# Feed-forward down product of a two-layer block: a 2x2 block product with seven block multiplications, its block sums on GpSimd, and the up products three steps ahead

## The diff under test

The down product of a step (512 rows x 256 hidden, times 256 hidden x 256) is taken as a product of 2x2 blocks. Seven products of blocks, 128 columns wide, take the place of eight; each is accumulated over the eight steps in its own 128-column region of PSUM, for each of two row tiles p. GpSimd forms the four sums of gelu blocks (`g_mix`), once per expert tile the four sums of weight blocks (`w2_mix`), and at the end of a block the outputs from the seven products (`y_mix`). The high and low parts now cover seven blocks of 256 columns and not four; the high part moves from VectorE to ScalarE (`g_high`), and VectorE keeps the low part (`g_low`). The scaling of the weights moves into the copies that make their high parts. The up products run three steps ahead (`LAG`), and the last block's end takes its row tiles in the pairs (0, 2) and (1, 3). Some small buffers are laid over others.

```diff
+    HB = IB // 2
+    HP = TB // 2
+    LAG = 3
+    PRODUCTS = ((1, 0), (5, 5), (2, 2), (3, 3), (4, 4), (6, 1), (0, 6))
...
-        zbuf = sb("zbuf", [P, 2, 2 * IB])
-        ebuf = sb("ebuf", [P, 2, 2 * IB])
-        ph = sb("ph", [P, 2, 2 * IB], F16)
-        pl = sb("pl", [P, 2, 2 * IB], F16)
+        xe = sb("xe", [P, 2, 8 * HB])
+        ph = sb("ph", [P, 2, 7 * HB], F16)
+        pl = sb("pl", [P, 2, 7 * HB], F16)
...
+        zbuf = xe[:, 0, :].rearrange("p (u c) -> p u c", u=2)
+        ebuf = xe[:, 1, :].rearrange("p (u c) -> p u c", u=2)
...
+        w1h, w1l = wview(0), wview(1)
+        w2h = vmat[:, 2 * n_w:2 * n_w + NQ * 7 * P].rearrange("p (q r) -> p q r", q=NQ)
+        w2l = xtTl[:, 0:NQ * 7 * P].rearrange("p (q r) -> p q r", q=NQ)
+        w2t = xtTh[:, :].bitcast(F32).rearrange("p (q r) -> p q r", q=NQ)
+        accm = xtTh[:, :].bitcast(F32)
...
+        def mreg(p, i):
+            return acc[:, 2 * p + i // 4, (i % 4) * P:(i % 4 + 1) * P]
+        def mcopy(i):
+            return accm[:, 0:HP * 7 * P].rearrange("p (a r) -> p a r", a=HP)[:, :, i * P:(i + 1) * P]
+        def slot(u, first, n=1):
+            return xe[:, u, first * HB:(first + n) * HB]
+        def ytile(h, dh):
+            return accs[:, HP * h:HP * h + HP, dh * P:(dh + 1) * P]
...
+            def w2_mix(q):
+                pool.wait_ge(w2_in[q], 16)
+                raw = w2f[:, q]
+                pool.tensor_tensor(w2t[:, q, 0:P], raw[:, 0, P:D], raw[:, 0, 0:P], ALU.subtract).then_inc(wchain, 1)
+                pool.tensor_tensor(w2t[:, q, P:2 * P], raw[:, 1, 0:P], raw[:, 0, 0:P], ALU.add).then_inc(wchain, 1)
+                pool.wait_ge(wchain, 3 * q + 1)
+                pool.tensor_tensor(w2t[:, q, 2 * P:3 * P], raw[:, 1, 0:P], w2t[:, q, 0:P], ALU.subtract).then_inc(wchain, 1)
+                pool.wait_ge(wchain, 3 * q + 3)
+                pool.tensor_tensor(w2t[:, q, 3 * P:4 * P], raw[:, 1, P:D], w2t[:, q, 2 * P:3 * P], ALU.subtract).then_inc(wt_ok, 1)
+            def g_mix(n, u):
+                pool.wait_ge(gelu_ok, 2 * n + 2)
+                pool.tensor_tensor(slot(u, 4, 2).rearrange("p (s c) -> p s c", s=2),
+                                   bass.AP(xe, u * 8 * HB + HB, [[16 * HB, P], [HB, 2], [1, HB]]),
+                                   bass.AP(xe, u * 8 * HB, [[16 * HB, P], [0, 2], [1, HB]]),
+                                   ALU.subtract).then_inc(schain, 1)
+                pool.wait_ge(schain, 2 * n + 1)
+                pool.tensor_tensor(slot(u, 6), slot(u, 2), slot(u, 4), ALU.add).then_inc(schain, 1)
+                pool.wait_ge(schain, 2 * n + 2)
+                pool.tensor_tensor(slot(u, 7), slot(u, 3), slot(u, 6), ALU.subtract).then_inc(s_ok, 1)
+            def y_mix(b, part):
+                if part == 0:
+                    pool.wait_ge(y_out, HP * (b + 1))
+                    if not isinstance(b, int) or b > 0:
+                        pool.wait_ge(fin_ok, b)
+                    pool.tensor_tensor(mcopy(1), mcopy(0), mcopy(1), ALU.add).then_inc(cchain, 1)
+                    pool.tensor_tensor(ytile(0, 1), mcopy(0), mcopy(2), ALU.add).then_inc(cchain, 1)
+                    pool.wait_ge(cchain, 4 * b + 2)
+                    pool.tensor_tensor(mcopy(0), mcopy(1), mcopy(3), ALU.add).then_inc(cchain, 1)
+                    pool.wait_ge(cchain, 4 * b + 3)
+                    pool.tensor_tensor(mcopy(1), mcopy(1), mcopy(4), ALU.subtract).then_inc(cchain, 1)
+                if part == 1:
+                    pool.tensor_tensor(ytile(0, 0), mcopy(0), mcopy(5), ALU.add).then_inc(yc_ok, 1)
+                    pool.wait_ge(cchain, 4 * b + 4)
+                    pool.tensor_tensor(ytile(1, 1), mcopy(1), mcopy(6), ALU.add).then_inc(yc_ok, 1)
+                    pool.tensor_tensor(ytile(1, 0), mcopy(1), mcopy(3), ALU.add).then_inc(yc_ok, 1)
+            pool.wait_ge(ht_ok, NB)
+            for q in range(3):
+                w2_mix(q)
+            for q in range(NQ):
+                g_mix(q, q % 2)
+                if q + 3 < NQ:
+                    w2_mix(q + 3)
+            with pool.Fori(1, NB) as b:
+                for q in range(NQ):
+                    g_mix(b * NQ + q, q % 2)
+                    if q in (3, 4):
+                        y_mix(b - 1, q - 3)
+                    if q == NQ - 1:
+                        power(PF + b - 1, 0)
+            for i, ts in enumerate(pairs):
                 part_power(PF + NB - 1 + i, 0, ts)
...
             def down(b, q, u, n, loaded=False, fresh=False):
                 pe.wait_ge(g_ok, n + 1)
                 if not loaded:
-                    pe.wait_ge(w2_hi, q + 1)
-                    pe.wait_ge(w2_lo, q + 1)
-                for t in range(TB):
+                    pe.wait_ge(w2_hi, 2 * q + 2)
+                    pe.wait_ge(w2_lo, 2 * q + 2)
+                for p in range(HP):
                     if q == 0 and not fresh:
-                        pe.wait_ge(y_out, TB * (b - 1) + t + 1)
-                    for s in range(2):
-                        c = s * IB + t * P
-                        pe.matmul(acc[:, t, 0:D], ph[:, u, c:c + P], w2h[:, q, s, :],
-                                  start=(q == 0 and s == 0), stop=False)
-                        pe.matmul(acc[:, t, 0:D], ph[:, u, c:c + P], w2l[:, q, s, :], start=False, stop=False)
-                        mm = pe.matmul(acc[:, t, 0:D], pl[:, u, c:c + P], w2h[:, q, s, :],
-                                       start=False, stop=(q == NQ - 1 and s == 1))
-                mm.then_inc(down_ok, 1)
-
...
+                        pe.wait_ge(y_out, HP * (b - 1) + p + 1)
+                    for i, (a, c) in enumerate(PRODUCTS):
+                        dst = mreg(p, i)
+                        gh = ph[:, u, a * HB + p * P:a * HB + p * P + P]
+                        gl = pl[:, u, a * HB + p * P:a * HB + p * P + P]
+                        wh, wl = w2h[:, q, c * P:(c + 1) * P], w2l[:, q, c * P:(c + 1) * P]
+                        pe.matmul(dst, gh, wh, start=(q == 0 and i % 4 == 0), stop=False, skip_group_check=True)
+                        pe.matmul(dst, gh, wl, start=False, stop=False, skip_group_check=True)
+                        mm = pe.matmul(dst, gl, wh, start=False, stop=(q == NQ - 1), skip_group_check=True)
+                    mm.then_inc(down_ok, 1)
 
             def ffn(b, first=False, last=False):
                 for q in range(NQ):
                     n = b * NQ + q
-                    if q + 2 < NQ:
-                        up(b, q + 2, q % 2, n + 2, loaded=not first)
+                    if q + LAG < NQ:
+                        up(b, q + LAG, (q + LAG) % 2, n + LAG, loaded=not first)
                     elif not last:
-                        up(b + 1, q + 2 - NQ, q % 2, n + 2, loaded=True)
-                    if last and q >= NQ - 2:
-                        continue
+                        up(b + 1, q + LAG - NQ, (q + LAG) % 2, n + LAG, loaded=True)
                     down(b, q, q % 2, n, loaded=not first, fresh=first)
-                if last:
-                    last_downs(b, b * NQ + NQ - 2)
 
             pe.wait_ge(ht_hi, NB - 1)
             pe.wait_ge(ht_lo, NB - 1)
-            for q in range(2):
-                up(0, q, q, q, first=True)
+            for q in range(LAG):
+                up(0, q, q % 2, q, first=(q < 2))
...
             def w2_high(q):
-                act.wait_ge(w2_sc, q + 1)
-                act.activation(w2h[:, q], w2f[:, q], ACT.Copy).then_inc(w2_hi, 1)
+                act.wait_ge(wt_ok, q + 1)
+                act.activation(w2h[:, q, 0:3 * P], w2f[:, q].rearrange("p s d -> p (s d)")[:, P:4 * P], ACT.Copy,
+                               scale=cs[:, q // FP:q // FP + 1]).then_inc(w2_hi, 1)
+                act.activation(w2h[:, q, 3 * P:7 * P], w2t[:, q], ACT.Copy,
+                               scale=cs[:, q // FP:q // FP + 1]).then_inc(w2_hi, 1)
 
             def gelus(q, u, n, fresh=False):
                 act.wait_ge(up_ok, n + 1)
                 if not fresh:
                     act.wait_ge(g_ok, n - 1)
                 for s in range(2):
-                    act.activation(ebuf[:, u, s * IB:(s + 1) * IB], sc[:, u, s, :], ACT.Gelu,
+                    act.activation(bass.AP(xe, u * 8 * HB + (2 + s) * HB, [[16 * HB, P], [-2 * HB, 2], [1, HB]]),
+                                   sc[:, u, s, :].rearrange("p (t c) -> p t c", t=2), ACT.Gelu,
                                    bias=b1sel[:, 2 * q + s:2 * q + s + 1], scale=1.0 / WSCALE).then_inc(gelu_ok, 1)
 
-            def ffn(b, last=False):
-                for q in range(2, NQ):
+            def g_high(n, u, fresh=False):
+                act.wait_ge(s_ok, n + 1)
+                if not fresh:
+                    act.wait_ge(down_ok, HP * (n - 1))
+                act.activation(ph[:, u], slot(u, 1, 7), ACT.Copy).then_inc(ghi_ok, 1)
+            def drain_m(b):
+                if not isinstance(b, int) or b > 0:
```

(185 more changed lines are left out.)

## The program it belongs to

```python
# x: 1 x 4096 x 256; W: 256 x 256; w1: 8 x 256 x 1024; w2: 8 x 1024 x 256
x = x + layernorm(attention(layernorm(x), W, b))          # exp(tanh(scores / distance)), no softmax
h = layernorm(x)
probs = softmax(h.mean(axis=1) @ gate_w)                  # one routing for the whole sequence
top_w, top_i = top_k(probs, 2); combine[top_i] = top_w / top_w.sum()
out = 0
for e in range(8):                                        # six of the eight weights are zero
    hmid = gelu(h @ w1[e] + b1[e], approximate=False)
    out = out + combine[e] * (hmid @ w2[e] + b2[e])
x = x + layernorm(out)
```

## The kernel as it stood

| what | value |
|---|---|
| time, median of 3 runs | 1087.4 us (1086.47 to 1087.57) |
| span of the profiled execution | 1084.7 us |
| PE busy | 1059.7 us (98%), 7425 matmuls |
| PEld (weight loads) busy | 712.6 us (66%) |
| DVE (VectorE) busy | 750.6 us (69%) |
| ACT (ScalarE) busy | 428.3 us (39%) |
| POOL (GpSimd) busy | 86.0 us (8%) |
| chain that ended last | PE 89%, DVE 7%, issue 3% |

### Its profile

How to read it: one execution, slowest core, us unless ns; L and a number is a source line. 1 busy time by engine, 2 the same in 40 slices (tenths; PEclk the granted TensorE clock), 3 DMA queues, 4 the chain that set the end, 5 groups by cost and what they waited for, 6 DMA issues and landing times.

```text
span 1084.7 us, 20164 instructions
## 1 busy us (share of the span) xinstructions
PE 1059.7 (98%) x7425; PEld 712.6 (66%) x7425; DVE 750.6 (69%) x1148; ACT 428.3 (39%) x520; POOL 86.0 (8%) x73
## 2 busy tenths in 40 slices
PE   7999999999999999999999999979999999999997
PEld 4666666666666666666666666667666666666665
DVE  6999588578578579569669669678654554553555
ACT  4655434443343443443343443365323222232221
POOL 1223001001001001002002002010000000000000
PEclk9999999999999999999999999998999999999999
DMA  9000000000000000000000000005000000000001
GB/s 320 1 0 0 1 1 0 0 0 0 0 0 0 0 0 0 0 0 0 0 0 0 0 1 1 0 1 194 2 1 20 19 0 19 19 0 19 19 1 40
DMA packets 14454, 18.39 MB, mean 17 GB/s; under 512 B 1312, under 2 KB 13920, under 8 KB 14048
## 3 DMA queue, kind: packets, MB, share of 16 engines
q1 hardware_dynamic: 13808, 18.06, 4.9%
q10 hardware_dynamic: 624, 0.04, 0.0%
HBM read 13.87 MB, written 4.23 MB: 17 GB/s over the span
## 4 chain that ended last, share of the span: by engine, by line
PE 89%; DVE 7%; issue 3%; DMA 0%; ACT 0%; POOL 0%; DVEq 0%
PE sc L411 27%; PE sc L540 15%; PE acc L423 9%; PE acc L425 9%; PE acc L427 9%; PE acc L554 5%; PE acc L557 5%; PE acc L556 5%; PE sc L398 2%; DVE htot L889 1%; DVE pl L836 1%; DVE ph L834 1%; DVE zbuf L826 1%; PE acc L452 1%; PE sc L384 1%
## 5 line engine op out<-in xcount | busy, mean ns | idle before, releaser
L423 PE MATMUL acc<-vmat,ph 128*128 (+1 forms) x1024 | 279.1, 273 | 3.2 <-DVE pl L836 3.2
L425 PE MATMUL acc<-vmat,ph 128*128 (+1 forms) x1024 | 280.0, 273 | 0.0
L427 PE MATMUL acc<-vmat,pl 128*128 (+1 forms) x1024 | 278.2, 272 | 0.0
L633 ACT ACTIVATE zbuf<-zbuf 128x1024 f32<-128x1024 f32 x128 | 135.3, 1057 | 344.0 <-DVE zbuf L826 343.9
L826 DVE TENSOR_TENSOR zbuf<-sc,lw 128x1024 f32<-128x1024 f32 x128 | 156.6, 1223 | 150.9 <-PE sc L411 150.1
L836 DVE TENSOR_TENSOR pl<-ebuf,ph 128x1024 f16<-128x1024 f32 x128 | 178.4, 1393 | 4.4
L721 ACT ACTIVATE ebuf<-sc,b1sel 128x512 f32<-128x512 f32 x128 | 81.0, 684 | 213.6 <-PE sc L540 213.6
L411 PE MATMUL sc<-xtTh,xnTh 128*128 (+1 forms) x512 | 152.2, 379 | 1.3 <-DVE xtTh L818 1.2
L411 PE MATMUL sc<-xtTl,xnTh 128*128 (+1 forms) x512 | 152.3, 379 | 0.0
L411 PE MATMUL sc<-xtTh,xnTl 128*128 (+1 forms) x512 | 152.3, 379 | 0.0
L1125 DVE CAST ph<-ebuf 128x1024 f16<-128x1024 f32 x64 | 44.4, 694 | 148.8 <-PE acc L557 148.7
(11 more groups left out here) (167 smaller groups left out, 1006.1 us busy)
## 6 DMA issues: line engine op xcount, KB each, us to landing
xres<-in_L_attn_x_dram SPq DMA_DIRECT2D x8, 512.0 KB, 6.7
lw<-in_L_ffn_w_dram SPq DMA_DIRECT2D x16, 256.0 KB, 5.8
out_dram<-xres SPq DMA_DIRECT2D x7, 512.0 KB, 2.9
lw<-lflat SPq DMA_DIRECT2D x1, 1792.0 KB, 12.9
lw<-lflat SPq DMA_DIRECT2D x1, 1232.0 KB, 10.0
xn_f<-in_L_ffn_b_dram SPq DMA_DIRECT2D x1, 1024.0 KB, 9.0
lw<-lflat SPq DMA_DIRECT2D x1, 1008.0 KB, 4.8
out_dram<-xres SPq DMA_DIRECT2D x2, 256.0 KB, 2.3
```

Source lines behind the costliest of these rows:

```text
L423: pe.matmul(acc[:, t, 0:D + 1], ph[:, u, s * IB + t * P:s * IB + (t + 1) * P], vtile(jt, 0, D + 1), start=(start and s == 0), stop=False)
L425: pe.matmul(acc[:, t, 0:D], ph[:, u, s * IB + t * P:s * IB + (t + 1) * P], vtile(jt, VLO, D), start=False, stop=False)
L427: mm = pe.matmul(acc[:, t, 0:D + 1], pl[:, u, s * IB + t * P:s * IB + (t + 1) * P], vtile(jt, 0, D + 1), start=False, stop=(stop and s == 1))
L633: act.activation(zbuf[:, u], zbuf[:, u], ACT.Tanh).then_inc(tanh_ok, 1)
```

## A guess before measuring

The serial loop of gelu pair, high part and low part, about 5.15 us a step, was taken to bind, not TensorE: 1087 - 3 + 15 (drains) + 4 (start and end) = 1103 us, 8 in 10 between 1089 and 1122.

## On the chip

New time over old: 1.0835, so slower.

The changed kernel takes 1177.9 us (1177.82 to 1179.4, four runs) where the kernel before takes 1087.49 us: a ratio of 1.0835 (95% interval 1.082 to 1.0851), 90 us slower.

A forecast was written before the change was run, and what follows sets the result against it.

The forecast's parts named there:

- TensorE sets the pace before: Feed-forward stage: TensorE limits at 5.21 us a step; after the change it alone would need 4.95 us, saving 17 us.
- A serial loop of gelu pair, high part (1.7 us) and low part (2.05 us): Feed-forward steps, ScalarE and VectorE: loop takes about 5.15 us and binds instead of TensorE, leaving 3 us gain in all.
- The drain of a block: Between gelu(2) and the high part of 1, inside the loop: 2.1 us from PSUM, seven times, 15 us more.
- GpSimd's sums run beside the loop and fit: Feed-forward steps: GpSimd's sums run beside the serial loop and fit; no time was added for them.
- Start and end: Weight sums on GpSimd at the start, block sums on VectorE before the last normalisation: about 4 us more.
- Strongest way to the other side: High and low parts much faster per element, so loop and most drains hide behind TensorE: about 1076 us; faster given 0.12.

## Review

### Why the prediction was right about the direction and wrong about the size

The forecast was 1103 us (1089 to 1122) and the measurement 1177.9 us, against 1087.5 us before.

**The main cause of the outcome is GpSimd's three sums of gelu blocks in every step.** With them left out and all else kept, the kernel took 1101.2 us: 77 of the 90 us are theirs. With the sums kept running at the same places of GpSimd's program on a scratch area, and almost no wait for them, it still took 1173.3 us: taking ScalarE's wait away gave back 0.8 us of the 8.8 us that a block of 512 rows loses. So the cost is that they run: an operation on GpSimd and a two-input one on VectorE behave as if they took turns, and the ones that were hit lie in the loop that feeds TensorE. The changed kernel's timeline has the sum of 256 columns at 0.73 us alone and 2.39 us beside the low part. The low part takes 2.02 us alone and 2.41 us behind a sum under way, the bias addition goes from 1.22 to 2.3 us, four normalisations from 1.38 to 3.3 us. With the sums on VectorE the kernel took 1128.5 us, 49 us less.

The changed kernel's trace splits the 8.8 us a block: ScalarE waits 3.8 us for the sums in two steps (1.49 and 2.35 us), VectorE waits 1.6 us for the reciprocal roots, the normalisations take 1.9 us more, and the low parts together 1.4 us more. In front of each of these three waits stands a stretched GpSimd sum: 3.05 us for 1.27 us, 3.06 us for 1.27 us, and 2.39 us for 0.73 us. Each is stretched by more than 1.6 us, and the second step has another at 1.59 us for 0.73 us, so by an estimate from these rows none of the three waits would be there without the stretching. The waits also need GpSimd's order of work, in which the sums queue behind block outputs and the roots behind sums; no run changed that order alone.

This agrees with the Trainium skill, "SBUF — State Buffer", section "Who interferes with whom": a VectorE instruction with two SBUF inputs and a GpSimd instruction that reads SBUF contend for a pair of ports that one of them holds for its whole instruction. It also says that VectorE operations with at most one SBUF input are spared outside the two-port modes, and that `tensor_scalar` is among those that can enter these modes. Here the batch statistics stay at 0.41 us beside the sums, and the fp32 normalisations, which are of that form, double.

Step by step:

- *TensorE sets the pace before, and 42 matmuls of 128 columns cost 56 ns each, so it alone would need 4.95 us a step and save 17 us.* Right. In the changed kernel down matmuls start 56 ns apart at full clock, and with the sums left out and the high and low parts cut to four blocks a step took 4.94 us and the kernel 1076.05 us, 11.4 us under the kernel before. From the first to the last down product that run saved 18.8 us (307.4 against 326.2 us); a longer start and end gave back 9 us. The Trainium skill, "TensorE: Matmul & The Clock Gate", section "Back-to-back issue gap", gives about 81 ns for sustained pairs of weight load and 128-column matmul; by that, an estimate, a down product would take 42 x 81 ns = 3.4 us. The trace has 56 ns, and the measurement decides.
- *A serial loop of gelu pair, high part (1.7 us) and low part (2.05 us) closes at 5.15 us and binds in TensorE's place.* Right in mechanism and nearly in size: without the sums the loop closes in 5.00 us, with the high part at 1.70 and the low part at 2.03 us. The loop with its drains costs 25 us (1101.2 less 1076.05). That 1101.2 us lies so near the forecast of 1103 us is partly luck: a loop shorter by 0.15 us in each of 64 steps takes off 10 us, and a start and end longer than forecast put 5 us back.
- *The drain of a block lies inside this loop and costs 2.1 us.* Right in kind, mis-sized: the step that holds it is 1.74 us longer than the others without the sums (6.74 against 5.00 us from gelu to gelu). Its four copies, 2.24 us when added up, overlap in the records and take 1.69 us.
- *GpSimd's sums run beside the loop and fit.* **This is the step that failed.** They fit by their own length (1.27 + 0.73 + 0.73 us of 5 us), and I took engines that run side by side for engines that do not touch each other. Their price was put at 0 and measured 77 us. Together, GpSimd's work in a block when alone (8 x 2.73 us of sums, 7 x 0.73 of block outputs, 1.0 of reciprocal roots: 27.9 us) and VectorE's two-input and normalising work (8 x 2.03 + 1.22 + 1.38 + 1.23 = 20.1 us) are 48 us, more than the 42 us of the block that they were to fit in. The lengths could have been estimated beforehand, as GpSimd takes 1.9 to 2.4 us for 1024 columns of two inputs in the trace of before; that the two have to be added is what these runs show.
- *Start and end cost 4 us.* Mis-sized, at 9 us. Without the sums the first down product starts 4.3 us later than before (755.18 against 750.85 us), and from the end of the last one to the end of the program 12.6 us pass where 7.7 us did: 9.3 us. With the sums, block 0 alone lost 17 us more (its drain starts at 813.5 us against 796.8 us without them); there ScalarE's high parts wait up to 2.95 us for GpSimd, which also makes the weight sums.
- *Strongest way to the other side: the loop hides behind TensorE, 1076 us.* With shorter high and low parts, and without the sums, the kernel took 1076.05 us. The branch was priced well but its condition was not met.

Opening the loop by four buffers in place of two, sums and all, gave 1149.9 us, 28 us less, about a third of the loss: GpSimd is then busy for 173.49 of 200 us and ScalarE waits for its sums and, 5.8 us a block, for TensorE before the drain. What is left open is what another order of GpSimd's work would give, and whether the seven products pay at all with a loop that stays below TensorE's 4.95 us. Nor was the lead of three steps of the up products tried alone.

### What to carry to other kernels

Before work is put on an idle GpSimd, add its time to that of VectorE's two-input operations and fp32 normalisations in the same stretch. Here the sum, 48 us, exceeded the block of 42 us, and the idle engine was not free; and as VectorE was in the loop that feeds TensorE, most of these meetings cost TensorE time. A product scheme that saves an eighth of the multiplications (here 0.26 us of a 5.2 us step) has to be judged by its additions and by the larger splits of high and low parts, each step of which must stay under the new, shorter TensorE time. Look for cycles of waits that the order of instructions on one engine closes across the others, and add up each: the longest sets the step; double buffers and up products three steps ahead did not open it here.

### What the runs showed that was not expected

- GpSimd and VectorE stretch each other where they meet: a GpSimd sum of 0.73 us takes 2.39 us beside a low part, and the bias addition on VectorE 2.28 us in place of 1.22 us.
- An fp32 normalisation of VectorE (one tensor input and scalars, 128x256) doubles from 0.41 to 0.82 us beside GpSimd's sums, while batch statistics of the same size stay at 0.41 us.
- For fp32 additions VectorE is faster than GpSimd even when both are alone: 0.69 against 1.27 us for 512 columns, 0.42 against 0.73 us for 256.
- TensorE's granted clock is 1.00 in 850 to 1050 us where it never waits (full, 2.4 GHz), and 0.95 in the changed kernel, where it stood idle for about 30 of the 200 us in gaps of up to 5 us before the down products. At the lower level (1.2 GHz) the 128-column matmuls start 0.11 us apart, one in seven in that window; no ScalarE or VectorE operation waited for TensorE there.
